# Count stage of a graph network: comparisons of 125 values, target offsets on ScalarE, joins of two tiles at once

### What does this kernel compute?

```python
h = jnp.maximum(_layernorm(x, axis=-1), 0.0)
msg = h[src] + edge_feats
agg_sum = jax.ops.segment_sum(msg, dst, num_segments=N)
deg = jax.ops.segment_sum(jnp.ones((src.shape[0],)), dst, num_segments=N)
agg_mean = agg_sum / jnp.maximum(deg, 1.0)[:, None]
...                                   # two linear layers with batch norm: x = x + ...
msgs = norm[:, None] * x[col]         # Chebyshev layers: 3 layers of order 6
return jax.ops.segment_sum(msgs, row, num_segments=num_nodes)
```

### Which lines change?

Each comparison makes 125 values per digit instead of 128, with the buffers packed to that. The target offsets move from one VectorE operation to four ScalarE operations, one for each part of the offsets, made one tile ahead. The staged sums and the staged features of two tiles lie side by side in one buffer each, and VectorE joins both at once, in the odd tiles. The path for inputs that the fast one does not cover is changed in the same sense and is not shown; the constants for the offsets are made in the stage before.

```diff
-def stage_sums(nc, s, b, act, i, q):
-
-    act.wait_ge(q.sums_joined, i + 1)
-    nc.scalar.activation(b.stageh[:, :], b.ps[0:T, SUMS * BANK:SUMS * BANK + s.HW], ACT.Copy,
-                         scale=1.0 / HSCALE).then_inc(q.sums_staged, 1)
-
-
-def stage_features(nc, s, b, act, i, odd, q, joined):
+def stage_sums(nc, s, b, act, i, odd, q, joined):
 
     if joined is not None:
         act.wait_ge(q.sums_joined, joined)
-    stage = (b.stagef0, b.stagef1)[odd]
-    nc.scalar.activation(stage[:, :], b.ps[0:T, FEATS * BANK:FEATS * BANK + s.D], ACT.Copy).then_inc(q.feats_staged, 1)
-
-
...
-            pool.wait_ge(q.rel_made, i + 1)
+            pool.wait_ge(q.rel_made, i - 1)
             load_targets(pool, s, b, A, i, odd, q)
         by_pairs(pool, load)
 
     def vector(dve):
-        both_iotas = tiles3(b.iotas[:, :], 2).rearrange("p (t r) h -> p t r h", t=2)
+        both_iotas = tiles3(b.iotas[:, :], 2).rearrange("p (t r) h -> p t r h", t=2)[:, :, 0:T, :]
 
         def compare(to, at, blocks):
-            nc_to = to[:, 0:blocks * 2 * P * 2].rearrange("p (w t r h) -> p w t r h", h=2, r=P, t=2)
+            nc_to = to[:, 0:blocks * 2 * T * 2].rearrange("p (w t r h) -> p w t r h", h=2, r=T, t=2)
             digit = b.digits[:, ds(at, blocks * 2 * HALF)].rearrange("p (w t h) -> p w t h", h=HALF, t=2)
-            return nc.vector.tensor_tensor(nc_to, digit.unsqueeze(3).broadcast_to([P, blocks, 2, P, HALF]),
-                                           both_iotas.unsqueeze(1).broadcast_to([P, blocks, 2, P, HALF]), ALU.is_equal)
+            return nc.vector.tensor_tensor(nc_to, digit.unsqueeze(3).broadcast_to([P, blocks, 2, T, HALF]),
+                                           both_iotas.unsqueeze(1).broadcast_to([P, blocks, 2, T, HALF]), ALU.is_equal)
 
...
-        def targets(i, odd, pair):
-
-            dve.wait_ge(dk_in[odd], 16 * NF * (pair + 1))
-            nc.vector.scalar_tensor_tensor(b.rel[:, :], dk[odd][:, :], b.tfirst[:, ds(i, 1)], b.goff[:, :],
-                                           ALU.subtract, ALU.subtract).then_inc(q.rel_made, 1)
-
         def hots(i, half):
 
             c0, c1 = HOTS[half]
             if half == 0:
-                dve.wait_ge(q.rel_made, i + 3)
+                dve.wait_ge(q.rel_made, i + 1)
                 dve.wait_ge(q.feats_used, i + 2)
             nc.vector.tensor_tensor(tiles3(b.oe[:, c0 * FB:c1 * FB], FB), wide(b.rel[:, c0:c1], FB),
                                     tiles3(b.iotas[:, 2 * P:], 2)[:, 0:FB, 0].unsqueeze(1).broadcast_to([P, c1 - c0, FB]),
                                     ALU.is_equal).then_inc(q.hots_made, 1)
 
-        def tile(i, odd, pair, joins=True):
+        def tile(i, odd, joined=None):
             for g in range(NG):
                 group(i, odd, g)
-                if g == 0:
-                    targets(i, odd, pair)
                 if g in (1, 2):
                     hots(i, g - 1)
-                if joins and g == 2:
-                    join_sums(nc, s, b, dve, i - 2, q)
-                if joins and g == 3:
-                    join_features(nc, s, b, dve, i - 2, odd, q)
-                if joins and g == 4:
-                    mean_of(nc, s, b, dve, i - 2, odd, q, b.agg if isinstance(i, int) else b.early)
-
-        dve.sem_inc(q.rel_made, 2)
-        dve.sem_inc(q.sums_joined, 1)
-        tile(0, 0, 0, False)
-        tile(1, 1, 0, False)
+                if joined is not None and g == 2:
+                    pair_sums(joined, 2)
+                if joined is not None and g == 3:
+                    pair_features(joined, 2)
+                if joined is not None and g == 4:
+                    pair_means(joined, 2, b.early)
+
+        def staged(n):
+
+            return (tiles3(b.stageh[:, 0:n * s.HW], s.HW), tiles3(b.stagef[:, 0:n * D], D), b.rdeg[:, 0:n], b.rdeg[:, 2:2 + n])
+
+        def pair_sums(pair, n):
+
+            h, f, degs, inverse = staged(n)
+            dve.wait_ge(q.sums_staged, 2 * pair + n + 1)
+            nc.vector.tensor_tensor(h[:, :, 0:D], h[:, :, 0:D], h[:, :, D:2 * D], ALU.add).then_inc(q.join_own, 1)
+            nc.vector.tensor_scalar(degs, h[:, :, 2 * D], HSCALE, 1.0, ALU.mult, ALU.max).then_inc(q.join_own, 1)
+
+        def pair_features(pair, n):
+
+            h, f, degs, inverse = staged(n)
+            dve.wait_ge(q.feats_staged, 2 * pair + n + 1)
+            dve.wait_ge(q.join_own, 4 * pair + 2)
+            nc.vector.tensor_tensor(f, f, h[:, :, 0:D], ALU.add).then_inc(q.join_own, 1)
+            nc.vector.reciprocal(inverse, degs).then_inc(q.join_own, 1)
+
+        def pair_means(pair, n, to):
+
+            h, f, degs, inverse = staged(n)
+            dve.wait_ge(q.join_own, 4 * pair + 4)
+            nc.vector.tensor_tensor(tiles3(to[:, ds(pair * (2 * D), n * D)], D), f, wide(inverse, D),
+                                    ALU.mult).then_inc(q.sums_joined, n)
+
+        for t in hot:
+            nc.vector.memset(t[:, 4 * T * GW:], 0.0)
+        tile(0, 0)
+        tile(1, 1)
         with dve.Fori(1, (G - 1) // 2) as pair:
-            tile(2 * pair, 0, pair)
-            tile(2 * pair + 1, 1, pair)
-        tile(G - 1, 0, G // 2)
-        for i in (G - 2, G - 1):
-            join_sums(nc, s, b, dve, i, q)
-            join_features(nc, s, b, dve, i, i % 2, q)
-            mean_of(nc, s, b, dve, i, i % 2, q, b.agg)
+            tile(2 * pair, 0)
+            tile(2 * pair + 1, 1, pair - 1)
+        tile(G - 1, 0)
+        for pair, n in ((G // 2 - 1, 2), (G // 2, 1)):
+            pair_sums(pair, n)
+            pair_features(pair, n)
+            pair_means(pair, n, b.agg)
 
...
-                o_m = tiles3(hot[slot][:, 2 * w * P * HALF:(2 * w * P + M) * HALF], HALF)
-                o_l = tiles3(hot[slot][:, (2 * w + 1) * P * HALF:(2 * w + 2) * P * HALF], HALF)
+                o_m = tiles3(hot[slot][:, 2 * w * T * HALF:(2 * w * T + M) * HALF], HALF)
+                o_l = tiles3(hot[slot][:, (2 * w + 1) * T * HALF:((2 * w + 1) * T + P) * HALF], HALF)
...
+        def targets(i, odd, pair):
+
+            act.wait_ge(dk_in[odd], 16 * NF * (pair + 1))
+            for j, n in enumerate(FC):
+                cols = slice(FAT[j], FAT[j] + n)
+                last = nc.scalar.activation(b.rel[:, cols], dk[odd][:, cols], ACT.Identity,
+                                            bias=b.nfirst[:, ds(i * NF + j, 1)])
+            last.then_inc(q.rel_made, 1)
+
+        def next_targets(i, odd, pair):
+
+            act.wait_ge(q.hots_made, 2 * i)
+            targets(i, odd, pair)
+
         def move_early():
 
-            act.wait_ge(q.sums_joined, G - 2)
+            act.wait_ge(q.sums_joined, G - 3)
             act.wait_ge(q.feats_used, G + 1)
             nc.scalar.activation(b.agg[:, 0:(G - 3) * D], b.early[:, 0:(G - 3) * D], ACT.Copy).then_inc(q.early_moved, 1)
             act.wait_ge(q.early_moved, 1)
 
-        def next_tile(j, odd, joined=None, last=False):
+        def next_tile(j, odd, pair, joined=None, more=True, last=False):
             if last:
                 move_early()
             for g in range(NG):
...
                     store_turned(nc, s, b, act, j, n, q)
                 if g == 1:
                     stage_features(nc, s, b, act, j, odd, q, joined)
-            stage_sums(nc, s, b, act, j, q)
+                if g == 3 and more:
+                    next_targets(j + 2, odd, pair + 1)
+            stage_sums(nc, s, b, act, j, odd, q, joined)
 
         start_counts(act, q)
+        targets(0, 0, 0)
         for g in range(NG):
             move_group(0, 0, g)
-        next_tile(0, 0)
-        next_tile(1, 1)
+            if g == 3:
+                next_targets(1, 1, 0)
+        next_tile(0, 0, 0)
+        next_tile(1, 1, 0)
         with act.Fori(1, (G - 3) // 2) as pair:
-            next_tile(2 * pair, 0, 2 * pair)
-            next_tile(2 * pair + 1, 1, 2 * pair + 1)
-        next_tile(G - 3, 0, G - 3)
-        next_tile(G - 2, 1, G - 2, True)
+            next_tile(2 * pair, 0, pair, 2 * pair)
+            next_tile(2 * pair + 1, 1, pair, 2 * pair)
+        next_tile(G - 3, 0, (G - 3) // 2, G - 3)
+        next_tile(G - 2, 1, (G - 3) // 2, G - 3, False, True)
         stage_features(nc, s, b, act, G - 1, 0, q, G - 1)
         for n in range(s.NCH):
             store_turned(nc, s, b, act, G - 1, n, q)
-        stage_sums(nc, s, b, act, G - 1, q)
+        stage_sums(nc, s, b, act, G - 1, 0, q, None)
```

More of the change, by code:

```diff
@@ L128, in place @@
         ("digits", P, 2 * G * HALF * WT, F16),
-        ("iotas", P, 2 * P * 2, F16), ("goff", P, FN, F32), ("tfirst", P, G, F32),
+        ("iotas", P, 2 * P * 2, F16), ("nfirst", P, G * len(FC), F32),
         ("dk0", P, FN, I32), ("dk1", P, FN, I32), ("rel", P, FN, F32), ("hs", T, G * s.HW, F16)])
@@ L132, in place @@
     c_at = run(digits, top, [
-        ("hot0", P, 2 * P * n0, F16), ("hot1", P, 2 * P * n0, F16),
+        ("hot0", P, 2 * T * n0 + 2 * (P - T), F16), ("hot1", P, 2 * T * n0 + 2 * (P - T), F16),
```

(36 more changed lines are left out.)

### What did one profiled run look like?

How to read it: one execution, slowest core, us unless ns; L and a number is a source line. 1 busy time by engine, 2 the same in 40 slices (tenths; PEclk the granted TensorE clock), 3 DMA queues, 4 the chain that set the end, 5 groups by cost and what they waited for, 6 DMA issues and landing times.

```text
span 953.2 us, 24578 instructions
## 1 busy us (share of the span) xinstructions
PE 850.4 (89%) x8964; PEld 534.7 (56%) x8964; DVE 687.3 (72%) x1593; ACT 300.4 (32%) x699; POOL 81.6 (9%) x162
## 2 busy tenths in 40 slices
PE   2258888888888889999999999999999999999997
PEld 1247777777777456455455554554555545555554
DVE  4889999999995366666666766666667666676664
ACT  0446776767676532211111121111111221111111
POOL 3511222222110200000000000000000000000000
PEclk9999999999999566999999999999999999999999
DMA  6254544545451300000000000000000000000001
GB/s 220 80 177 149 157 150 141 166 137 170 126 174 46 64 2 2 1 1 1 1 1 1 1 1 1 1 1 2 1 1 1 1 1 1 1 1 1 1 6 29
DMA packets 34145, 48.11 MB, mean 50 GB/s; under 512 B 15991, under 2 KB 20443, under 8 KB 34082
## 3 DMA queue, kind: packets, MB, share of 16 engines
q1 hardware_dynamic: 27298, 42.25, 13.8%
q0 software_dynamic: 4224, 1.90, 1.7%
q10 hardware_dynamic: 2560, 3.10, 1.0%
HBM read 41.44 MB, written 5.79 MB: 50 GB/s over the span
## 4 chain that ended last, share of the span: by engine, by line
PE 59%; DVE 1%; ACT 1%; issue 1%
PE ps L1293 51%; PE ps L1276 4%; PE ps L1311 3%; PE ps L979 1%; DVE sum L1489 1%; ACT other L1412 0%; ACT hN L1399 0%; ACT bB L1399 0%; DVE ua L1549 0%; DVE ua L1527 0%; DVE hc L1552 0%; ACT hTp L1387 0%
## 5 line engine op out<-in xcount | busy, mean ns | idle before, releaser
L1293 PE MATMUL ps<-C,vs 125*128 125x500 f16 (+1 forms) x2625 | 516.5, 352 | 0.0
L1293 PEld LDWEIGHTS ps<-C,vs 125*128 125x128 f16 x2625 | 240.3, 98 | 239.3 <-issue 2.2
L1412 ACT ACTIVATE other<-ps 64x250 f32<-64x250 f32 (+1 forms) x195 | 71.4, 366 | 428.5 <-PE ps L1293 427.4
L658 DVE TENSOR_TENSOR hot<-digits,iotas 128x2560 f16<-128x2560 f16 x125 | 185.0, 1482 | 11.1 <-PE ps L725 8.5
L1489 DVE TENSOR_TENSOR sum<-ps,other 64x250 f32<-64x250 f32 (+1 forms) x195 | 79.0, 405 | 124.7 <-ACT other L1412 122.5
L725 PE MATMUL ps<-hot 128*128 128x125 f16 x1250 | 95.7, 222 | 29.3 <-DVE hot L658 28.3
L773 ACT ACTIVATE C<-ps 125x625 f32 (+1 forms) x125 | 90.0, 721 | 65.5 <-PE ps L725 64.0
L725 PEld LDWEIGHTS ps<-hot 128*128 128x128 f16 x1250 | 76.6, 99 | 41.3 <-ACT C L773 23.5
L512 ACT ACTIVATE C<-ps 125x500 f32 (+3 forms) x175 | 88.5, 540 | 16.8 <-PE ps L492 16.8
L486 PE MATMUL ps<-hs,C 125*128 125x129 f16 x625 | 70.4, 222 | 15.9 <-ACT stageh L519 15.5
L598 POOL DMA_DIRECT2D dk<-in_dst_dram x100 | 54.5, 545 | 172.1 <-issue 172.1
(11 more groups left out here) (177 smaller groups left out, 632.3 us busy)
## 6 DMA issues: line engine op xcount, KB each, us to landing
fx<-in_edge_attr_dram SPq DMA_DIRECT2D x50, 352.0 KB, 3.5
fx<-in_edge_attr_dram SPq DMA_DIRECT2D x25, 384.0 KB, 3.8
fx<-in_edge_attr_dram SPq DMA_DIRECT2D x25, 320.0 KB, 3.6
key_dram<-keyf SPq DMA_DIRECT2D x4, 512.0 KB, 9.0
key_dram<-keyf ACTq DMA_DIRECT2D x4, 512.0 KB, 7.9
dk<-in_dst_dram POOLq DMA_DIRECT2D x50, 5.5 KB, 3.2
xa<-in_x_dram SPq DMA_DIRECT2D x1, 781.2 KB
h_dram<-xca SPq DMA_DIRECT2D x1, 781.2 KB
```

The costliest lines, as they stand in the source:

```text
L658: return nc.vector.tensor_tensor(nc_to, digit.unsqueeze(3).broadcast_to([P, blocks, 2, P, HALF]), both_iotas.unsqueeze(1).broadcast_to([P, ...
L1293: last = nc.tensor.matmul(ps[:, at:at + kn * T], source[:, k * 2 * D:(k + 1) * 2 * D], b.C[:, k * s.NP + k0 * T:k * s.NP + (k0 + kn) * T], ...
L1412: last = nc.scalar.activation(other[n % 2][to_row:to_row + D, 0:w], ps[row:row + D, at + k * T:at + k * T + w], ACT.Copy)
```

### How fast was the old version?

| what | before |
| --- | --- |
| median of three runs | 954.07 us |
| the profiled execution | 954.94 us, span 953.2 us |
| busy over the span: TensorE, VectorE, ScalarE | 89%, 72%, 32% |
| busy from 150 to 200 us: TensorE, VectorE, ScalarE | 42.00, 48.47, 34.63 us |
| TensorE's granted clock from 50 to 300 us | 1.00 of full speed |

### What happened to the run time?

The kernel now needs 3.8% more time.

The change makes the kernel slower: 991.76 us (median of four runs, 990.93 to 992.07) beside 954.07 us for the kernel before (four runs, 953.85 to 957.13), a ratio of 1.0383 over all these runs with a 95% interval of 1.0367 to 1.0398. The profiled execution spans 990.4 us instead of 953.2.

The account below looks back on a forecast made before the run. It took a loop of three engines to bound the count stage. A pair takes 21.55 instead of 19.5 us; eleven pairs add 23 us, the other tiles give back 1, giving 976 us, range 965 to 985.

Parts of the forecast that it names:

- The loop across three engines: Count stage: comparisons 1 to 3 through group 4, not VectorE's load, set tile length; even tiles take about 9.4 us.
- The chain of the stall: Odd tile: mean, staging, group 2's move, chunk 2's store in order, so chunk 4's turn comes at 211.85, not 209.45.
- the remaining 2.69 us to the next comparison 1 follow unchanged: Odd tile, from chunk 4's turn to next comparison 1: stays 2.69 us, so the tile takes about 12.15 us.
- The offsets on ScalarE: Count stage: four small ScalarE operations, under 0.25 us each, fit into its idle 1.44 us.
- A faster kernel: Count stage, stall covered: only the shorter loop counts, 0.3 us in 25 tiles, giving 947 us; chance of faster 0.10.

### Why was the prediction right in its direction and too low in its size?

**The main cause is a wait that the change makes longer.** An even tile's features may be staged only after VectorE has joined the pair before, behind comparison 4 of the odd tile. ScalarE stands 3.4 us for it, 11 times, and TensorE 2.15 us behind ScalarE, and behind 10 of the 11 stops its clock falls to half for a while. Raising that one wait by one join in the kernel before, and nothing else, gave 991.87 us; the change itself measures 991.76. With the whole change but the features staged where no join holds them, the kernel took 951.06 us; the kernel before took 955.98 us beside these runs.

**The loop across three engines: right.** The prediction said that a tile's length is a loop through comparisons 1 to 3, group 3, the turn of chunk 4, the features and group 4, and not VectorE's full load. Even tiles, without a join, dropped from 9.75 to 9.46 us (forecast 9.4; a comparison lost 28 ns, not the 35 it was given), although VectorE's busy time fell by more, 0.5 us a tile (687.3 to 674.2 us over 25 tiles); the rest became waiting (its wait for TensorE at comparison 1 went from 0.31 to 0.91 us).

**The chain of the stall: right, within 0.1 us.** The prediction put the mean's end, the staging, the move of group 2 and the store of chunk 2 in a row, and the turn of chunk 4 at 9.46 us after comparison 1. It came at 9.36 us (201.61 to 210.97).

**The step that failed: "the remaining 2.69 us to the next comparison 1 follow unchanged".** This is the stretch from the turn of chunk 4 on; in the odd tile that was read it took 4.13 us. TensorE had stood for 2.15 us, its granted clock then was 0.50 to 0.53, and the features took 2.75 instead of 1.54 us. Eleven odd tiles lasted 12.06 to 13.98 us, 13.23 on average, not 12.15. With TensorE kept busy by extra matmuls for part of that stop, and the wait left in place, the clock stayed at 1.00, the features took 1.54 us, odd tiles 12.08 us at most, and the kernel took 977.18 us: the forecast's 976 was in effect the price of the wait at full clock. The Trainium skill describes the pattern on its page "TensorE: Matmul & The Clock Gate", section "HAM oscillation — how this bites in real kernels": there a kernel waits for a transfer between the bursts of matmuls in its loop, longer than the 2.15 us here, and each step starts throttled. The trace of the change shows the low clock behind 10 of its 11 shorter stops, with features of 1.78 to 2.78 us, and not behind one (1.54 us).

**The offsets on ScalarE: right in effect, low in size.** The four operations were forecast to fit into ScalarE's idle time. Each took 0.31 us, not under 0.25, but they overlap (0.91 us together) and do fit: ScalarE's wait for TensorE ahead of group 4's move in even tiles fell from 1.44 to 0.69 us. The Trainium skill, page "ScalarE: Activation LUTs", section "What ACT_TABLE_LOAD costs", gives about 280 ns plus 0.833 ns for each element to an operation whose bias is an operand, which for 11 elements is an estimate of 289 ns; the trace has 316 ns, a little more.

**A faster kernel did not come.** The prediction gave 947 us, a gain of 7, for the case that the join finishes before ScalarE reaches the staging; ScalarE was there 3.4 us earlier. That gain was also too large: without the stall the kernel took 951.06 us beside 955.98 for the kernel before, a gain of 4.9, since the join of two tiles' sums leaves even tiles but takes 0.27 us of the loop in odd ones, which stay at 9.74 us.

### What carries over to other kernels?

When two steps are joined into one, look at who may write their buffers again: the release moves to the later of the two, and an engine that works in order stands there with everything behind it. A place of its own for each tile's features (here in the array that holds the result) turned a loss of 37.7 us into a gain of 4.9. And when a stall of the matrix engine is priced, price what follows it too: in the tile read, the work behind a stop of 2.15 us ran at about half clock and took 1.44 us longer.

### What did the runs show of the hardware that was not expected?

After a stop of TensorE of 2.15 us the granted clock stood at 0.50 of full speed (1.2 of 2.4 GHz) through the turn and most of the features, and at 1.00 again for group 4 (from 214.20). It did not always fall so early. Behind another stop of 2.15 us in the kernel after, TensorE worked at 1.00 from 188.72 to 190.10 at least before the clock fell; those features took 1.78 us, and group 4 came under the low clock instead (the windows have the columns of those above):

```profile
188.72 0.39 PE L491 MATMUL ps<-ident,C 125*128 125x125 f16 x4 [2.15 <-ACT C L511]
```

```profile
188.70:190.10 1.40, 1.38 (x80) 1.28 (x84) 0.00 (x0) 1.40 (x4) 0.00 (x0) 1.00 0.00 0
190.90:193.50 2.60, 2.60 (x27) 2.60 (x26) 1.36 (x1) 1.31 (x4) 0.55 (x2) 0.50 0.32 79
```

And it did not fall each time: the same stop of 2.15 us ahead of the turn at 256.91 was followed by features at full speed, and that tile lasted 12.06 us. This is the timeline of the kernel after at that tile:

```profile
255.50 0.22 ACT L527 ACTIVATE stagef<-ps 125x64 f32<-125x64 f32 x1 [3.41 <-DVE early L703]
...
256.91 0.39 PE L491 MATMUL ps<-ident,C 125*128 125x125 f16 x4 [2.15 <-ACT C L511]
...
257.23 1.54 PE L746 MATMUL ps<-fx,oe 128*32 128x64 f32 x88
...
259.61 1.46 DVE L648 TENSOR_TENSOR hot<-digits,iotas 128x2500 f16<-128x2500 f16 x1 [2.77 <-PE ps L733]
```

What tells the one stop from the other ten was not tried. With 20 extra matmuls in the stop (1.26 us), a rest of 1.04 us left the clock at 1.00 from 50 to 330 us, behind all eleven stops.
